# Row-grouped cross-attention scores, gates from repeated columns, and identity products in planned places

**Trace summary.** One profiled execution on the slowest core, in us unless ns is written; L12 is line 12 of the kernel. 1 busy time (PEld: TensorE's weight loads), 2 busy tenths in 40 slices (PEclk: granted clock), 3 DMA queues, 4 the chain that ended last, 5 costly groups with the idle time before them and its releaser, 6 DMA issues.

```text
span 943.1 us, 17002 instructions
## 1 busy us (share of the span) xinstructions
PE 825.2 (87%) x6194; PEld 543.0 (58%) x6194; DVE 717.5 (76%) x1704; ACT 575.4 (61%) x1180; POOL 439.3 (47%) x453
## 2 busy tenths in 40 slices
PE   1699997999999978789987999898999998877998
PEld 0445564655877732467863445565677774335776
DVE  3877876987787589787778788678878757979763
ACT  0348866886657553456643879596855756444672
POOL 4346554764553225553333566456655420555420
PEclk9889998999999999899986999998999999999998
DMA  7610000000000000000000000000000000000000
GB/s 102 145 34 1 1 2 1 2 1 2 1 1 1 1 1 0 1 1 1 7 18 0 1 2 1 1 2 1 2 2 1 1 1 1 0 1 1 2 7 17
DMA packets 30733, 8.69 MB, mean 9 GB/s; under 512 B 20451, under 2 KB 30267, under 8 KB 30651
## 3 DMA queue, kind: packets, MB, share of 16 engines
q1 hardware_dynamic: 25904, 7.23, 3.7%
q10 hardware_dynamic: 4747, 0.37, 0.4%
HBM read 6.55 MB, written 1.05 MB: 8 GB/s over the span
## 4 chain that ended last, share of the span: by engine, by line
PE 50%; DVE 29%; ACT 9%; issue 7%; POOL 4%; SPq 1%; DMA 0%; DVEq 0%; POOLq 0%; ACTq 0%
PE psum L800 7%; PE psum L808 6%; PE psum L951 5%; PE psum L970 4%; DVE nmax L1524 4%; PE psum L939 4%; ACT room_p L1270 4%; DVE scratch L1704 3%; DVE sm L1699 3%; PE psum L977 3%; PE psum L821 3%; DVE wide_k L1621 2%; DVE stat L1651 2%; DVE sm L1708 2%; PE psum L785 2%
## 5 line engine op out<-in xcount | busy, mean ns | idle before, releaser
L1920 POOL TENSOR_TENSOR room_p<-room_p,rrec 128x1024 f32<-128x1024 f32 (+3 forms) x128 | 159.4, 1253 | 101.8 <-DVE rrec L1528 101.3
L1270 ACT ACTIVATE room_p<-psum,nmax 128x512 f32<-128x512 f32 x256 | 173.4, 705 | 14.5 <-DVE nmax L1524 14.3
L1524 DVE TENSOR_REDUCE nmax<-psum 128x2 f32<-128x1024 f32 x128 | 153.9, 1209 | 25.5 <-PE psum L800 25.5
L1961 POOL TENSOR_TENSOR rstd<-var_eps,minus_half 128x2 f32<-128x2 f32 x96 | 67.5, 703 | 179.4 <-DVE var_eps L1662 166.5
L1979 POOL TENSOR_TENSOR scratch<-scratch,sm 128x616 f32<-128x616 f32 x64 | 78.1, 1229 | 104.2 <-DVE sm L1710 104.2
L800 PE MATMUL psum<-wide_k,wide_q 32*128 32x512 f32 x512 | 106.8, 644 | 16.2 <-DVE scratch L1540 8.1
L808 PEld LDWEIGHTS psum<-ident,room_p 128*128 128x128 f32 x640 | 70.3, 143 | 47.1 <-issue 30.8
L808 PE MATMUL psum<-ident,room_p 128*128 128x128 f32 x640 | 86.4, 282 | 2.8 <-DVE room_p L1540 2.6
L970 PE MATMUL psum<-wide_k,wide_q 128*128 128x308 f32 x256 | 80.2, 445 | 4.6 <-ACT wide_q L1466 2.2
L1400 ACT ACTIVATE wide_v<-psum 77x1024 f32<-77x1024 f32 x64 | 64.0, 1012 | 28.8 <-PE psum L977 28.6
L977 PE MATMUL psum<-ident,scratch 128*77 128x128 f32 x512 | 68.1, 277 | 8.0 <-POOL scratch L1979 5.0
(11 more groups left out here) (259 smaller groups left out, 1686.9 us busy)
## 6 DMA issues: line engine op xcount, KB each, us to landing
x_in<-in_x_dram SPq DMA_DIRECT2D x8, 128.0 KB, 2.3
li_a<-in_L_xattn_a_li_w_dram SPq DMA_DIRECT2D x4, 256.0 KB, 4.4
out_dram<-x SPq DMA_DIRECT2D x8, 128.0 KB, 1.8
wq_a<-in_L_xattn_a_wq_dram SPq DMA_DIRECT2D x2, 256.0 KB, 3.6
wo_a<-in_L_xattn_a_li_w_dram SPq DMA_DIRECT2D x2, 256.0 KB, 4.0
wide_o<-in_L_ffn_w_dram SPq DMA_DIRECT2D x2, 256.0 KB, 4.1
moe_w<-in_L_ffn_w_dram SPq DMA_DIRECT2D x2, 256.0 KB
wk_a<-in_L_xattn_a_wk_dram SPq DMA_DIRECT2D x1, 256.0 KB, 4.9
```

Of the source, the lines that this page charges most:

```text
L1270: ins = A(p_ring[:, n % P_RING, g, :], ps[:, k, :], ACT.Exp, bias=nmax[b][:, n % 2, g:g + 1], accum_out=rsum[b][:, n % 2, g:g + 1])
L1524: V.tensor_reduce(nmax[b][:, n % 2, 2 * p:2 * p + 2], ps, AX_X, ALU.max, negate=True).then_inc(*by("row_max", n, p))
L1920: G.tensor_tensor(part_p, part_p, last(rrec[b][:, n % 2, 2 * p:2 * p + 2], T - (n % NT) * P), ALU.mult).then_inc(*by("p_scaled", n, p))
L1961: return G.tensor_tensor(dst, src, minus_half[0:src.shape[0], :].to_broadcast([src.shape[0], n]), ALU.pow).then_inc(*by(*tell))
```

**Starting point.**

- time, median of 3 runs: 950.37 us
- the profiled execution: its time / its span: 944.86 us / 943.1 us
- TensorE busy: 825.2 us (87%), 6194 instructions
- TensorE weight loads: 543.0 us (58%)
- VectorE busy: 717.5 us (76%)
- ScalarE busy: 575.4 us (61%)
- GpSimd busy: 439.3 us (47%)
- mean granted TensorE clock: 0.962 of full speed

**Reference program.**

```python
# first cross attention ("a2"): 16 heads of 32 channels
q = jnp.einsum('bsc,hcd->bhsd', xn, wq)
k = jnp.einsum('btc,hcd->bhtd', yn, wk)
a = jax.nn.softmax(jnp.einsum('bhsd,bhtd->bhst', q, k) * D ** (-0.5), axis=-1)
o = jnp.einsum('bhst,bhtd->bhsd', a, v)
...
# mixture of experts: 8 experts of 64 hidden channels, top 2
gates = _top_k_softmax(logits, TOP_K)
h = jax.nn.gelu(jnp.einsum('bsd,edh->bseh', x, w1) + b1, approximate=False)
expert_out = jnp.einsum('bseh,ehd->bsed', h, w2) + b2
out = jnp.einsum('bse,bsed->bsd', gates, expert_out)
```

**Patch.** Five things change. The scores of the first cross attention (`a2`) are made by four matmuls of 64 rows x 154 columns in two row groups, in place of two of 128 rows x 308 columns; the heads lie in another order in the unit, and the values' product follows it. The gates are spread straight from the token-major gates: a gate's column, repeated 64 times, is the weight, and the identity is the moving operand; the transposed gates serve the bias product alone, which moves to the end of the sum. Products of the identity with itself, `FILLERS`, 128 columns each and up to four in one matmul, are written into the bank that a part is about to use, after the bank is free and before the part's waits for its operands, which all stand behind `room` now. The preparation's plan entries gain a dependence each, and GpSimd spreads the second cross attention's keys after a wait for its last products of gated linear attention. All values of `PLAN` and `LEAN` are others, so the order of parts and the assignment of banks differ everywhere.

```diff
 PLAN = {
-    "a1.d.dve": 0.95, "a1.e.act": 0.57, "a1.g.0.pool": 1.35, "a1.g.1.pool": 2.03, "a1.g.2.pool": 1.09,
+    "a1.d.dve": 0.48, "a1.e.act": 0.44, "a1.g.0.pool": 2.61, "a1.g.1.pool": 2.06, "a1.g.2.pool": 1.7,
...
+FILLERS = {
+    (0, 0, ('in_norm', 0)): 6, (0, 0, ('mix_norm', 0)): 1, (0, 0, ('mixed', 0)): 7, (0, 0, ('a1_norm', 0)): 13, (0, 0, ('in_norm', 1)): 2,
+    (0, 0, ('a1_norm', 1)): 2, (0, 0, ('a1', 'v', 15)): 3, (0, 0, ('a2_h_norm', 0)): 2, (0, 0, ('ffn_norm', 1)): 3, (0, 0, ('ffn', 1)): 2,
+    (0, 0, 'gla_rms'): 2, (0, 0, ('xa_norm', 0)): 6, (0, 0, ('xa_q', 0)): 8, (0, 0, ('xa', 's', 0, 0)): 2, (0, 0, ('xa', 't', 0, 0)): 5,
...
+    (1, 1, ('xa_q', 0)): 2,
 }
...
-                def room(*key):
+                def room(*key, part=None):
+
                     name, _, before = SLOTS[(b, it) + key]
                     for other, n in before:
                         pe.wait_ge(sem("free_" + other), n)
-                    return slot(name), (sem("full_" + name), 1)
+                    ps = slot(name)
+                    n = FILLERS.get((b, it, part), 0)
+                    while n > 0:
+                        k = min(n, 4)
+                        out = ps[:, 0:k * P] if name.startswith("one") else ps[:, 0, 0:k * P]
+                        mm(out.rearrange("p (k t) -> p k t", k=k), ident[:, :], bc(ident[:, :], k), start=True, stop=True)
+                        n -= k
+                    return ps, (sem("full_" + name), 1)
...
-        part("m", "prep", "dve", 1.3, at)
-        chain("m", "prep", at, ("pool", 2.8))
+        part("m", "prep", "dve", 1.3, at, ("prep", "act"))
+        chain("m", "prep", ("prep", "dve"), ("pool", 2.8))
...
-                        for k in range(2):
-                            f = 2 * hf + k
-                            m = mm(ps[:, k, 0:HG * CK], wide_q[b][:, 0 if t == "xa" else f, tok(i)], xk_wide[b][:, f].rearrange("p h t -> p (h t)"), start=True, stop=True)
+                        if t == "xa":
+                            for k in range(2):
+                                f = 2 * hf + k
+                                m = mm(ps[:, k, 0:HG * CK], wide_q[b][:, 0, tok(i)], xk_wide[b][:, f].rearrange("p h t -> p (h t)"), start=True, stop=True)
+                        else:
+
+                            for e in range(2):
+                                f = 2 * hf + e
+                                for k in range(2):
+                                    r = slice(2 * DH * k, 2 * DH * k + 2 * DH)
+                                    m = mm(ps[:, k, 2 * CK * e:2 * CK * e + 2 * CK], wide_q[b][r, f, tok(i)], xk_wide[b][r, f, 2 * k:2 * k + 2].rearrange("p h t -> p (h t)"), start=True, stop=True)
...
-                pe.wait_ge(*at("gates", h))
-                ps, full = room("gatesT", h)
+                for j in range(2):
+                    ps, full = room("gate_fm", h, j, part=("moe_mix", h, j))
+                    if j == 0:
+                        pe.wait_ge(*at("gates", h))
+                    for n in range(2):
+                        m_ = 2 * j + n
+                        for t, i in mine:
+                            for k in range(2):
+                                m = mm(ps[64 * k:64 * k + 64, n * TH + t * P:n * TH + (t + 1) * P], gates[b][h][:, t, 2 * m_ + k:2 * m_ + k + 1].to_broadcast([P, 64]), ident[:, :],
+                                       start=True, stop=True, tile_position=(0, 64 * k))
+                    m.then_inc(*full)
+                    yield "moe_mix", h, j
+                ps, full = room("gatesT", h, part=("moe_gates_fm", h))
                 for n, i in mine:
                     m = pe.transpose(ps[0:NX, tok(n)], gates[b][h][:, n, :], ident[:, :])
                 m.then_inc(*full)
                 yield "moe_gates_fm", h
-                pe.wait_ge(*emptied("gatesT", h))
-                for j in range(2):
-                    ps, full = room("gate_fm", h, j)
-                    for n in range(2):
-                        m = mm(ps[:, half(n)], expert_rows[:, 2 * j + n, :], gatesT[b][h], start=True, stop=True)
-                    m.then_inc(*full)
-                    yield "moe_mix", h, j
```

More of the change, by code:

```diff
@@ L68 @@
[L68 to L82, removed]
@@ new lines @@
+    "ffn_norm.pe": 0.34, "gla.c.dve": 1.37, "gla.g.pe": 3.03, "gla.q.pool": 1.42, "gla.s.pe": 1.53,
+    "gla.u.dve": 1, "gla_exp.act": 1.22, "gla_in.act": 0.51, "gla_in.dve": 2.08, "gla_in.pe": 2.25,
+    "gla_log.act": 2.5, "gla_log.dve": 1.32, "gla_norm.act": 0.36, "gla_norm.dve": 0.29, "gla_norm.pe": 0.17,
+    "gla_out.dve": 1.65, "gla_out.pe": 1.19, "gla_out.pool": 0.78, "gla_ready.dve": 1.56, "gla_rms.act": 0.56,
+    "gla_rms.dve": 3.26, "gla_rms.pe": 1.26, "gla_soft.act": 2.14, "gla_sq.act": 1.04, "gla_sq.dve": 0.71,
@@ new lines @@
+    "gla_sq.pe": 2.39, "gla_sum.act": 0.73, "in_norm.act": 0.16, "in_norm.dve": 0.92, "in_norm.pe": 0.57,
+    "in_stats.dve": 0.42, "in_stats.pool": 0.62, "keys_a2.pool": 3.99, "keys_xa.pool": 2.14,
+    "ln1_norm.dve": 0.88, "ln1_norm.pool": 1.08, "ln1_pre.dve": 0.36, "ln2_norm.dve": 1.5,
+    "ln2_norm.pool": 0.71, "ln2_pre.dve": 0.3, "mix_kv.act": 1.16, "mix_kv.pe": 2.6, "mix_norm.act": 0.85,
+    "mix_norm.dve": 0.27, "mix_norm.pe": 0.38, "mix_scan.dve": 1.94, "mixed.dve": 2.41, "mixed.pe": 0.3,
@@ new lines @@
+    "mixed.pool": 1, "moe_gates.dve": 0.7, "moe_gates_fm.act": 0.14, "moe_gates_fm.pe": 0.32,
+    "moe_hid.act": 1.04, "moe_hid.pe": 0.82, "moe_mix.dve": 0.41, "moe_mix.pe": 0.34, "moe_norm.act": 0.42,
+    "moe_norm.dve": 0.34, "moe_norm.pe": 0.5, "moe_out.dve": 0.4, "moe_out.pe": 2.34, "moe_rnorm.pool": 0.67,
+    "moe_route.pe": 0.64, "moe_top.act": 0.2, "moe_top.dve": 0.6, "prep.act": 0.28, "prep.dve": 1.72,
+    "prep.pool": 0.92, "prep_c.dve": 0.31, "prep_w.act": 0.58, "prep_w.pe": 1.28, "shift.dve": 0.9,
@@ L86 @@
+    "shift.pe": 1.51, "shift.pool": 1.18, "ungated.pool": 0.89, "xa.e.act": 0.99, "xa.m.dve": 1.6,
+    "xa.o.act": 0.87, "xa.p.pool": 0.99, "xa.r.dve": 1.46, "xa.s.pe": 1.12, "xa.t.pe": 1.41, "xa.v.pe": 0.46,
+    "xa.x.act": 0.44, "xa_norm.act": 0.13, "xa_norm.dve": 0.55, "xa_norm.pe": 0.19, "xa_out.dve": 1.9,
+    "xa_out.pe": 1.32, "xa_out.pool": 1.04, "xa_q.act": 0.13, "xa_q.pe": 0.9, "y_a1.pool": 0.33,
+    "y_a2.pool": 0.41, "y_b1.pool": 1.24, "y_b2.pool": 1.86, "y_xa.pool": 1.03,
 }
 LEAN = {
[13 rows of a table removed]
@@ L123 @@
-    "xa_norm.dve": -1, "xa_norm.pe": 0.38, "xa_out.dve": 0.6, "xa_out.pe": 0.52, "xa_out.pool": -1,
-    "xa_q.act": -0.63, "xa_q.pe": -0.57, "y_a1.pool": 0.83, "y_a2.pool": -0.61, "y_b1.pool": 0.4,
-    "y_b2.pool": -0.23, "y_xa.pool": 0.8,
[13 rows of a table added]
+    "ck_a2.pe": -0.01, "ck_xa.act": -1, "ck_xa.pe": 0.26, "ck_xa.pool": -0.21, "ctx_norm.act": -0.92,
+    "ctx_norm.dve": -0.3, "ctx_norm.pe": -0.44, "ctx_stats.dve": -0.68, "ctx_stats.pool": 0.26,
+    "ffn.dve": -0.28, "ffn.pe": -0.51, "ffn.pool": 0.97, "ffn_hid.act": 0.34, "ffn_hid.pe": 0.3,
@@ new lines @@
+    "ffn_norm.act": 0.22, "ffn_norm.dve": 0.32, "ffn_norm.pe": -0.84, "gla.c.dve": -0.07, "gla.g.pe": 0.78,
+    "gla.q.pool": -0.97, "gla.s.pe": 0.94, "gla.u.dve": 0.12, "gla_exp.act": -1, "gla_in.act": 0.33,
+    "gla_in.dve": -0.85, "gla_in.pe": -0.37, "gla_log.act": 0.24, "gla_log.dve": -0.17, "gla_norm.act": -0.09,
+    "gla_norm.dve": -0.57, "gla_norm.pe": -1, "gla_out.dve": 0.52, "gla_out.pe": 0.03, "gla_out.pool": -0.33,
+    "gla_ready.dve": -0.55, "gla_rms.act": -0.05, "gla_rms.dve": 0.87, "gla_rms.pe": 0.44,
@@ new lines @@
+    "gla_soft.act": 0.51, "gla_sq.act": -0.76, "gla_sq.dve": 0.79, "gla_sq.pe": -0.55, "gla_sum.act": 0.22,
+    "in_norm.act": 0.8, "in_norm.dve": -0.28, "in_norm.pe": 0.07, "in_stats.dve": -0.06,
+    "in_stats.pool": -0.15, "keys_a2.pool": 0.95, "keys_xa.pool": 0.46, "ln1_norm.dve": -0.57,
+    "ln1_norm.pool": -0.38, "ln1_pre.dve": -0.51, "ln2_norm.dve": -0.55, "ln2_norm.pool": -0.98,
+    "ln2_pre.dve": 0.54, "mix_kv.act": -0.83, "mix_kv.pe": 0.52, "mix_norm.act": 0.69, "mix_norm.dve": 0.12,
@@ new lines @@
+    "mix_norm.pe": 0.63, "mix_scan.dve": -0.12, "mixed.dve": 0.07, "mixed.pe": -0.81, "mixed.pool": -0.96,
+    "moe_gates.dve": 0.13, "moe_gates_fm.act": -0.8, "moe_gates_fm.pe": 0.04, "moe_hid.act": 0.71,
+    "moe_hid.pe": 0.01, "moe_mix.dve": -0.38, "moe_mix.pe": -0.22, "moe_norm.act": -0.01,
+    "moe_norm.dve": -0.18, "moe_norm.pe": -0.28, "moe_out.dve": 0.95, "moe_out.pe": 0.64,
+    "moe_rnorm.pool": 0.28, "moe_route.pe": -0.04, "moe_top.act": 1, "moe_top.dve": 0.89, "prep.act": -0.8,
+    "prep.dve": 0.4, "prep.pool": 0.44, "prep_c.dve": 0.33, "prep_w.act": -0.71, "prep_w.pe": 0.52,
@@ new lines @@
+    "shift.dve": 0.34, "shift.pe": -0.75, "shift.pool": 0.39, "ungated.pool": 0.3, "xa.e.act": 1,
+    "xa.m.dve": 1, "xa.o.act": 1, "xa.p.pool": 0.03, "xa.r.dve": -0.22, "xa.s.pe": -0.94, "xa.t.pe": -1,
+    "xa.v.pe": -0.23, "xa.x.act": 0.93, "xa_norm.act": -0.81, "xa_norm.dve": 0.8, "xa_norm.pe": -0.19,
```

(164 more changed lines are left out.)

63 lines of the change are left out of this document (15 added, 48 removed), and 55 rows, old and new, of tables (FILLERS, LEAN, PLAN).

**Forecast.** The prediction took TensorE, busy 87% of the span, to bound most of the kernel. Its terms summed as 950 - 12 - 2 - 9 + 5 - 2 = 930 us, shaded to 932, with a range of 914 to 949.

**After the run.** Faster: a run takes 3.7% less time than it did.

The changed kernel takes 915.35 us (median of 4 runs, 913.62 to 916.54) against 950.35 us: a ratio of 0.9632, 95% interval 0.9613 to 0.965, or 35 us less. The profiled execution took 914.68 us with a span of 912.9 us. The profiled execution of the kernel before (944.86 us, granted clock 0.962) was faster than all 30 others of it in this case (947.52 to 958.84 us; clock 0.941 to 0.959 where it is on record), so the two spans differ by 943.1 - 912.9 = 30.2 us only. Of these 30.2 us, TensorE's idle time gave 117.9 - 75.0 = 42.9 us (span less busy time), while its busy time grew by 837.9 - 825.2 = 12.7 us.

What follows compares the result with a forecast made beforehand.

Steps and rivals of the forecast that it cites:

- Two row groups halve the score products; -12 us.: First cross attention's scores: a unit falls from 1.23 to about 0.62 us, 20 us less TensorE work, 60% counted: -12 us.
- my 12: First cross attention's scores: 60% of 20 us less TensorE work counted, as the chain partly goes over VectorE: -12 us.
- The gates: equal work, -2 us for the transposition and copy off the way.: Gates, 17.8 us before: work about equal; a transposition and a copy leave the way to them, eight times: -2 us.
- The identity products cost 40 us and pay only through the clock: -9 + 5 us.: 176 identity blocks: 40 us of added TensorE work; -9 us through the clock, +5 us where products delay ready work.
- the ceiling of the clock: Most that identity products could gain through TensorE's granted clock, 0.962 on average: 36 us, of which a quarter was taken.
- the risk that I had named for a slower end: Over half of 40 us of products displaces real work, scores' saving becomes a wait for VectorE: about 956 us; slower 0.12.
- The re-planned order: -2 us, unsupported by rows.: Order of parts and preparation, re-planned: taken as -2 us, with no profile rows behind it.

**Why the prediction was right in its time and wrong in its sum.**

The kernel became 35 us faster (950.35 to 915.35 us). **The main cause is the new order of the parts** (with the PSUM banks that the scheduler assigns along with it): with all of the new code but no identity products, the kernel takes 952.9 us in the order of the kernel before and 926.6 us in the new one, 26 us or 3% less, at nearly the same granted TensorE clock (0.964 and 0.961 in the profiled executions). The identity products bring the remaining 11 us (926.6 to 915.35 us), and only in this order. The new score form is worth 10.4 us within the new order and nothing without it, so that it overlaps with the order's share and can't be added to it. I forecast 932 us with a range of 914 to 949. The time lies inside, 1.35 us above the lower end, and that is partly luck: the term that turned out largest, the order, stood in the sum with 2 us and without rows, and the width of the range covered it.

- **"Two row groups halve the score products; -12 us."** The mechanism is there, the size of a unit was a little off: a unit fell from 1.23 to 0.72 us in the chain (forecast 0.62), 15.7 us of TensorE work over both passes (forecast 20). The Trainium skill, TensorEngine Tiling (Array Packing), section Theoretical Speedup, gives up to 2x for a contraction of 64 rows or less; the trace shows 1.23 / 0.72 = 1.7x. Putting the old form back into the changed kernel costs 10.4 us, close to my 12. But my sum treated this as a saving of its own, and that step failed: the new form alone, in the kernel before and its order, gave 951.4 us against 950.1. The saved work was there, and was given back. Two things are seen and neither was isolated: the median clock fell from 0.953 to 0.945, and, in the trace with the new gates added in the same order, TensorE's work fell from 825.2 to 810.8 us while its idle time rose from 117.9 to 135.5 us, 8.4 us of it a wait for the gates.
- **"The gates: equal work, -2 us for the transposition and copy off the way."** The new form has four times the instructions of half the columns (256 for 64), not twice as I wrote; in two column groups that is equal work, as I took it. It went from 17.8 to 15.7 us in the changed kernel and to 18.2 us in the old order. In the old order the new gates with the new scores took 952.9 us, against 951.4 us with the new scores alone: no gain to be measured. What the gates bring in the new order wasn't run.
- **"The identity products cost 40 us and pay only through the clock: -9 + 5 us."** The net was too small, and so was the cost. They cost 50.7 us: I priced all blocks as parts of full 512-column matmuls, but 17 of the matmuls hold one block of 128 columns and take 0.42 us each, where four blocks together take 1.05. Against that, TensorE's idle time fell by 34.1 us and its other work by 29.1 us, -12.5 us in the profiled executions. I had the ceiling of the clock about right (the mean went from 0.961 to 0.991), but took a quarter of it where most was recovered. The same products in the old order cost 7.3 us: of their 51.5 us only 22.2 fell into idle time, and other work became 18.1 us shorter, which does not cover the remaining 29.3. That is the risk that I had named for a slower end; it exists, but for another order.
- **"The re-planned order: -2 us, unsupported by rows."** This is the step that failed most: 26 us with the new code. The 10.4 us that the scores are worth in the new order overlap with these 26. The rows could have shown how much was at stake: TensorE stood idle for 117.9 us of 943, and of the chain 29% was VectorE, in a kernel of two independent batches. The new order lets one batch reach gated linear attention 13 us earlier, whose main part serves one batch at a time, and lets both batches end their expert stage within 12 us instead of 35. TensorE's idle time fell from 135.5 to 109.1 us by the order and its banks (the profiled executions are 21 us apart, the medians 26). I had no way to foresee from the values themselves which way this would go: the old planning values with the new code, without products, gave 1031 us.

The Trainium skill, TensorE: Matmul & The Clock Gate, section What's actually happening, says that the throttled state is the default and activity releases it. The trace agrees where only products were added: between the passes, with TensorE busy for 31.5 us in 43 us without them and 31.4 us in 39 us with them, the granted clock rose from 0.76 to 1.00. In the old order the products raised the clock too, from 0.959 to 0.970 over the whole kernel, and yet the time grew by 7.3 us: a higher clock alone doesn't pay for the products.

Open: whether the order of the parts or the assignment of banks does it was not separated. The order wasn't run with the old code, nor the old gate form in the new order. Where the saving of the new scores goes in the old order was not isolated.

**What to carry to other kernels.**

When a diff carries both code and a new static order, treat the order as a term of its own size: take the bottleneck engine's idle time and its waits on the chain as what is at stake, and measure it by running the new code in the old order as a list, not by the old planning values: here the list gave 952.9 us and the old values 1031 us. Look in that run for waits that neither kernel has (here 8.4 us for the gates), as the old list may not suit the new code. The same filler products gained 11 us in the order that they were placed for and cost 7.3 us in another, so place them again after every change of the order. Before reading a difference out of two traces, set the time of each beside the median of its kernel; here one trace was 5 us off its kernel's median, about as much as the effect that was sought.

**What the runs showed of the hardware.**

- With the new scores alone in the old order, TensorE has less work and the mean granted clock is lower, 0.945 (ten executions, 0.943 to 0.949) against 0.953 for the kernel before (13 executions, 0.941 to 0.959), at the same time within 0.3%. One kernel by itself spans 0.941 to 0.962 from execution to execution.
- A unit of scores as eight instructions of 64 rows x 154 columns in two row groups takes 0.72 us in the chain, as four of 128 rows x 308 columns 1.23 us: 1.7x. The median duration of one instruction falls from 423 to 291 ns.
- A weight given as one column repeated 64 times showed no extra cost: the 256 products with it occupied 15.7 us, 61 ns each, with a mean of 276 ns for one; products of 32-column weights and the same 128 moving columns took 278 ns.
- Products of the identity with itself raised the granted clock between the passes from 0.76 to 1.00. A matmul of 512 columns took 1.05 us of TensorE's time and one of 128 columns 0.42 us, so short ones cost more for each column.
